# The first mixture of experts on sorted tokens: routes and scatter in the self-attention, tiles of 512 rows with their expert loaded by register, gather in the next stage

## The chip, the cores and the metric

The kernel runs on one core of a Trainium2 chip. Its time is the device time of one execution in microseconds (us); smaller is better. PE is TensorE, DVE VectorE, ACT ScalarE, POOL GpSimd, SP SyncE, which here only issues DMAs.

## The reference

x holds 32 batches of 128 tokens of width 128. Four blocks are added to it in turn:

```python
x = x + L0_xattn(layernorm(x), ctx)      # 16 heads, differential, 120 context rows
x = x + L0_ffn(layernorm(x))             # below
x = x + L1_xattn(layernorm(x), ctx)      # 16 heads, 120 context rows
x = x + L1_ffn(layernorm(x))             # 4 layers, 4 experts, 2 per token
...
# L0_ffn: causal attention of 16 heads, then 8 experts, 2 per token, F = 512
h = layernorm(x + attn(x) @ w_o, g1, b1)
topv, topi = top_k(softmax(h @ wg), 2)
w = one_hot(topi) * topv / topv.sum()
y = gelu(h @ w1[e] + bb1[e]) @ w2[e] + bb2[e]     # tanh form, every expert e
return layernorm(h + sum_e w[e] * y[e], g2, b2)
```

The sum over e has two terms that aren't zero for each token.

## The kernel before

The program is five stages that follow each other: the cross-attention xa0 (32 loops of one batch), the self-attention sa (16 loops of two batches), the mixture m0, the cross-attention xa1 (16 loops of two batches) and the mixture m1 (four layers). x (`X`) and h (`H`) stay on chip. At the end of a stage its semaphores are cleared, so nothing of the next one starts before.

In each stage every engine has its own program, written by hand: a loop over p whose pieces work on tiles p+3, p+2, ... p-2, so that heads of later tiles lie among the tail of earlier ones. Order on an engine is the order of those lines, and nothing but semaphores ties the engines to each other. In `attention` the loops stand at L310 (POOL), L372 (ACT), L520 (DVE) and L682 (PE). PE writes scores into two banks (`psA`), DVE takes the maxima out of them (`head_max`, L423), ACT the exponentials, POOL spreads keys and queries (L280, L289) and adds the output bias (L272). head_stats on DVE (L402, L406), two small operations on POOL (L264, L266) and head_norm on DVE (L415) give the layernorm.

`mixture` (L717) is dense in m0: the tokens stand in 8 chunks of 512, and each of the 8 experts is applied to each chunk, 64 steps. The chosen experts' weights, zero for the others, are multiplied into an expert's output (`m_gs`, sent through memory by SP to reach all partitions) and POOL adds the outputs up (L956). A step has 4 groups of W1 and 4 groups of W2, each of three matmuls of 512 columns, since a float32 operand is split into a high and a low float32r part (HI*HI, LO*HI, HI*LO; `three_passes`, L1273 to L1275): 24 matmuls. The W2 groups of a step are those of the expert before, so that ACT's two gelus (L1042, L1044) and DVE's low part (L1146) have a group's time:

```python
for f in range(FT):
    if g < G:
        after(pe, h_ready, FT * (g - 1) + f + 1)
        three_passes(psR[:, f, :], ...)              # W1 of expert g
    if g > 0:
        pe.wait_ge(hlo_ready, FT * i + f + 1)
        mm = three_passes(psY[:, i % 2, :], ...)     # W2 of expert i = g - 1
```

The weights of m0 are read, split and kept on chip within the stage (SP L865, L866).

## Time and profile before

| | |
|---|---|
| median of 3 runs | 2178.43 us (2177.63 to 2179.65) |
| profiled execution | 2177.24 us |
| its span | 2175.5 us |
| PE busy in the span | 2046.0 us (94%) |
| DVE, ACT, POOL busy | 1655.7, 1458.4, 976.2 us |
| moved by DMA | 76.18 MB, mean 35 GB/s |

The span is the time from the first to the last instruction; 1.7 us of the execution lie outside it. Busy shares are means over five stages with different limits, so they are read stage by stage below.

### The profile page before, as it was taken

The numbers are of one execution on the slowest core, as the hardware profiler recorded it, in microseconds if no ns is written. First come the engines' busy times: TensorE is split into PE (matmuls) and PEld (weight loads), VectorE is DVE, ScalarE is ACT, GpSimd is POOL, SyncE is SP. The second block draws the span as 40 slices with busy tenths as digits, with TensorE's granted clock in tenths as the row PEclk, the third lists the DMA queues.
The fourth block names the chain that finished last, engine by engine and source line by source line (L and its number), as shares of the span: only waits on it lengthen the run. The fifth ranks groups of instructions, "written<-read, shape, count | busy, mean of one in ns | idle before, by whom it ended". The sixth has DMA issues, their size and how long they took to land. (4 is left out here: it accounts for less than half of the span.)

```text
span 2175.5 us, 41999 instructions
## 1 busy us (share of the span) xinstructions
PE 2046.0 (94%) x14624; PEld 1447.7 (67%) x14624; DVE 1655.7 (76%) x3905; ACT 1458.4 (67%) x2669; POOL 976.2 (45%) x1120
## 2 busy tenths in 40 slices
PE   6999999899995999999789996999999999999998
PEld 3555555344443788888546665778877887787776
DVE  4888886577764888888669975777877787787775
ACT  2666665244443888888636653877877887788886
POOL 3444442244431244544445532664466446544443
PEclk9999999699997999999879996999999999999999
DMA  2000000000002211111100002211121112111111
GB/s 58 7 7 8 8 8 2 15 2 2 2 2 72 68 45 45 47 47 48 32 20 13 11 2 70 59 49 40 50 62 55 46 51 61 50 40 40 49 50 58
DMA packets 63904, 76.18 MB, mean 35 GB/s; under 512 B 8848, under 2 KB 34448, under 8 KB 63696
## 3 DMA queue, kind: packets, MB, share of 16 engines
q1 hardware_dynamic: 63696, 73.50, 11.4%
q8 instruction: 119, 1.95, 0.4%
q14 instruction: 89, 0.73, 0.1%
HBM read 70.99 MB, written 2.49 MB: 34 GB/s over the span
## 5 line engine op out<-in xcount | busy, mean ns | idle before, releaser
L1146 DVE TENSOR_TENSOR m_hp<-m_h,m_hp 128x512 fp32r<-128x512 f32 x768 | 625.9, 831 | 226.6 <-ACT m_hp L1044 221.8
L956 POOL TENSOR_TENSOR m_yT<-m_yT,m_yg 128x512 f32<-128x512 f32 x152 | 242.2, 1593 | 484.8 <-DVE m_yg L1159 484.8
L1042 ACT ACTIVATE m_h<-m_psR,m_b1f 128x512 f32<-128x512 f32 x512 | 355.6, 694 | 154.5 <-PE m_psR L1275 124.1
L1044 ACT ACTIVATE m_hp<-m_psR,m_b1f 128x512 fp32r<-128x512 f32 x512 | 352.6, 689 | 0.0
L1273 PE MATMUL m_psR<-m_xe,m_ws 128*128 128x512 f32 x768 | 316.6, 412 | 0.0
L361 ACT ACTIVATE xa_E<-xa_psB 120x512 f32<-120x512 f32 x384 | 208.5, 595 | 145.9 <-PE xa_psB L613 145.9
L1273 PE MATMUL m_psY<-m_hp,m_ws 128*128 128x512 f32 x768 | 302.9, 394 | 2.3 <-DVE m_hp L1146 2.3
L1275 PE MATMUL m_psR<-m_xe,m_ws 128*128 128x512 f32 x768 | 304.3, 396 | 0.0
L1274 PE MATMUL m_psR<-m_xe,m_ws 128*128 128x512 f32 x768 | 303.3, 395 | 0.0
L1275 PE MATMUL m_psY<-m_hp,m_ws 128*128 128x512 f32 x768 | 302.9, 394 | 0.0
L1274 PE MATMUL m_psY<-m_hp,m_ws 128*128 128x512 f32 x768 | 300.7, 392 | 0.0
L423 DVE TENSOR_REDUCE xa_M<-xa_psA 128x4 f32<-128x480 f32 x384 | 233.4, 649 | 38.5 <-PE xa_psA L587 34.3
L587 PE MATMUL xa_psA<-xa_Kbd,xa_QK 32*128 32x480 f32 x768 | 230.1, 645 | 1.1 <-DVE xa_M L423 0.6
L604 PE MATMUL xa_psB<-xa_Qbd,xa_QK 32*120 32x512 f32 x768 | 223.8, 645 | 0.1
L1042 ACT ACTIVATE m_h<-m_psR,m_b 128x512 f32<-128x512 f32 x256 | 177.1, 692 | 47.0 <-PE m_psR L1275 20.6
L280 POOL TENSOR_TENSOR xa_Kbd<-xa_QK,xa_mask 128x480 f32<-128x480 f32 x96 | 94.7, 987 | 215.0 <-ACT xa_QK L342 215.0
L1044 ACT ACTIVATE m_hp<-m_psR,m_b 128x512 fp32r<-128x512 f32 x256 | 175.2, 684 | 0.0
L1273 PEld LDWEIGHTS m_psY<-m_hp,m_ws 128*128 128x128 f32 x768 | 143.9, 187 | 37.5 <-issue 2.4
L1275 PEld LDWEIGHTS m_psR<-m_xe,m_ws 128*128 128x128 f32 x768 | 144.9, 189 | 33.9
L1274 PEld LDWEIGHTS m_psY<-m_hp,m_ws 128*128 128x128 f32 x768 | 144.5, 188 | 34.4
L1275 PEld LDWEIGHTS m_psY<-m_hp,m_ws 128*128 128x128 f32 x768 | 144.3, 188 | 33.6
L1274 PEld LDWEIGHTS m_psR<-m_xe,m_ws 128*128 128x128 f32 x768 | 146.0, 190 | 27.5
(201 smaller groups left out, 3693.2 us busy)
## 6 DMA issues: line engine op xcount, KB each, us to landing
m_gs<-m_gd SPq DMA_DIRECT2D x192, 256.0 KB, 3.3
m_raw<-in_m_w SPq DMA_DIRECT2D x48, 256.0 KB, 3.8
out_x<-X SPq DMA_DIRECT2D x8, 256.0 KB, 3.8
xa_cx<-in_ctx SPq DMA_DIRECT2D x32, 60.0 KB, 1.8
xa_cx<-in_ctx SPq DMA_DIRECT2D x16, 120.0 KB, 2.3
xa_wT<-in_xa_w SPq DMA_DIRECT2D x2, 256.0 KB, 2.8
m_gd<-m_gT SPq DMA_DIRECT2D x32, 8.0 KB
X<-in_x SPq DMA_DIRECT2D x1, 256.0 KB, 2.9
```

The lines of the kernel that those rows point to most:

```text
L280: nc.gpsimd.tensor_tensor(Kbd[:, n % 2, k, :, :], QK[:, n % 3, o:o + S].unsqueeze(1).to_broadcast([P, 4, S]), mask[:, j:j + 4].unsqueeze(2 ...
L361: nc.scalar.activation(E[0:S, 2 * (rnd % 2) + a, :], psB[0:S, a, :], ACT.Exp).then_inc(e_ready, 1)
L423: nc.vector.tensor_reduce(M[:, rnd // 2, 4 * r:4 * r + 4], psA[:, a, 0:4 * S].rearrange("t (j s) -> t j s", j=4), AX.X, ALU.max, negate=Tr ...
L587: mm = nc.tensor.matmul(psA[:, a, 0:4 * S], QK[mine, n % 3, o:o + P], Kbd[mine, n % 2, k, :, :], start=True, stop=not causal)
L604: nc.tensor.matmul(psB[0:S, a, :], QK[mine, n % 3, o:o + S], Qbd[mine, n % 2, k, :, :], start=True, stop=False)
L956: tt(yT[:, k % 2, :], yT[:, k % 2, :], yg[:, e % 2, :], ALU.add).then_inc(y_summed, 1)
L1042: nc.scalar.activation(h32[:, f, :], psR[:, f, :], GELU, bias=bias)
L1044: nc.scalar.activation(hp[:, g % 2, HI, f, :], psR[:, f, :], GELU, bias=bias).then_inc(h_ready, 1)
L1146: nc.vector.tensor_tensor(hp[:, g % 2, LO, f, :], h32[:, f, :], hp[:, g % 2, HI, f, :], ALU.subtract).then_inc(hlo_ready, 1)
L1273: nc.tensor.matmul(out, stationary(HI), moving(HI), start=start, stop=False)
L1274: nc.tensor.matmul(out, stationary(LO), moving(HI), start=False, stop=False)
L1275: return nc.tensor.matmul(out, stationary(HI), moving(LO), start=False, stop=stop)
```

## The change

Nothing changes in m1. In the other four stages:

- xa0 gets side work (`prep`). SP reads the 16 weight halves of m0 (8 experts, W1 and W2), POOL splits each into high and low part, SP stores them as one block of 128x2056 for each expert in memory (`parts8`), the biases beside them, and writes zeros over the whole array of sorted rows (`rows`): 71 blocks of 512 rows, 256 KB each.
- sa gets `route`, three loops behind the tile's own h: PE turns h and multiplies it with the router's weights, DVE takes the first and second largest logit (`route_pick`), PE counts with a triangular matrix how many rows of the tile go to each expert before each token, DVE makes a row number from it for each of a token's two experts (`route_place`), and POOL scatters the tile's rows of h to these places in `rows` by indirect DMA (four to a loop). The stage's loop runs to N+5 and not to N+2. POOL also adds the second layernorm's bias b2 to X.
- m0 is `experts`, a loop of T = 23 tiles of 512 rows, all of one expert each. From the counts DVE makes a table with the expert and the block of each tile; SP reads it into a register (`value_load`) and loads the block of rows (256 KB, two buffers) and the expert's weights (1.05 MB, four buffers) from the address that results. PE turns the rows (four transposes), makes the 24 matmuls, turns the output back (four more), and SP stores it in the place of the rows. No POOL work is left in the stage.
- xa1 gets `merge`, from three loops earlier (FIRST = -6): POOL gathers the two outputs of each token by indirect DMA (four to a loop), DVE sums them with their weights and makes the layernorm's statistics and its product, POOL scales and adds to X. head_stats of a tile waits for it.

```diff
...
+            def load_part(i):
+                m, which = i // 2, i % 2
+                after(sp, part_ready, i - 1)
+                to = raw[:, i % 2, :]
+                src = prep["w2" if which else "w1"][m]
+                sp.dma_start(to.rearrange("p (t m) -> p t m", m=P) if which else to,
+                             src.rearrange("(t p) m -> p t m", p=P) if which else src).then_inc(raw_in[i % 2], 16)
...
+            def store_part(i):
+                m, which = i // 2, i % 2
+                sp.wait_ge(part_ready, i + 1)
+                sp.dma_start(prep["to"][m, :, 2 * BANK * which:2 * BANK * which + 2 * BANK],
+                             parts[:, i % 2, :, :].rearrange("p k f -> p (k f)").bitcast(F32)).then_inc(part_out[i % 2], 16)
...
+            def blank_rows(n):
+                whole = prep["rows"].shape[0]
+                sp.wait_ge(blank_ready, 1)
+                for i in range(whole * (n - 2) // (N - 2), whole * (n - 1) // (N - 2)):
+                    sp.dma_start(prep["rows"][i], blank[:, :]).then_inc(blanked, 16)
...
+            def split_part(i):
+                pool.wait_ge(raw_in[i % 2], 16 * (i // 2 + 1))
+                after(pool, part_out[i % 2], 16 * (i // 2))
+                src, to = raw[:, i % 2, :], parts[:, i % 2, :, :]
+                nc.gpsimd.tensor_tensor(to[:, 0, :], src, env.zero[:, 0:1].to_broadcast([P, BANK]),
+                                        ALU.add).then_inc(part_high, 1)
+                pool.wait_ge(part_high, i + 1)
+                nc.gpsimd.tensor_tensor(to[:, 1, :], src, to[:, 0, :], ALU.subtract).then_inc(part_ready, 1)
...
+            def scatter(n):
+                pool.wait_ge(pos_ready, n + 1)
+                for k in range(nb):
+                    for c in range(2):
+                        b = nb * n + k
+                        nc.gpsimd.indirect_dma_start(route["to"], bass.IndirectOffsetOnAxis(ap=env.pos[:, b, c:c + 1], axis=0),
+                                                     H[:, b, :], None).then_inc(env.scattered, 16)
...
+            def gather(n):
+                after(pool, y_merged, n - 1)
+                for k in range(nb):
+                    for c in range(2):
+                        b = nb * n + k
+                        nc.gpsimd.indirect_dma_start(ya[:, n % 2, k, c, :], None, merge["from"],
+                                                     bass.IndirectOffsetOnAxis(ap=env.pos[:, b, c:c + 1], axis=0)
+                                                     ).then_inc(y_in[n % 2], 16)
...
+            def merge_add(n):
+                pool.wait_ge(zm_ready, n + 1)
+                x = X[:, nb * n:nb * n + nb, :]
+                chain.link(nc.gpsimd.tensor_tensor(zm[:, :, :], zm[:, :, :], gm[:, :].unsqueeze(1).to_broadcast([P, nb, P]),
+                                                   ALU.mult))
+                nc.gpsimd.tensor_tensor(x, x, zm[:, :, :], ALU.add).then_inc(x_merged, 1)
...
+            for p in range(FIRST, LAST):
+                if merge and has(p + 6):
+                    gather(p + 6)
...
+            def route_pick(n):
+                link, tt = chain.link, nc.vector.tensor_tensor
+                dve.wait_ge(lg_ready, n + 1)
+                for src, top, mine in ((lg, m1, k1), (l2, m2, k2)):
+                    if src is l2:
+                        link(nc.vector.scalar_tensor_tensor(l2[:, :, :], k1[:, :, :], 3.0 * NEG, lg[:, :, :],
+                                                            ALU.mult, ALU.add))
+                    link(nc.vector.tensor_reduce(top[:, :], src[:, :, :], AX.X, ALU.max))
+                    link(tt(t1[:, :, :], src[:, :, :], top[:, :].unsqueeze(2).to_broadcast([P, nb, R8]), ALU.is_ge))
+                    link(tt(t1[:, :, :], t1[:, :, :], rank[:, :].unsqueeze(1).to_broadcast([P, nb, R8]), ALU.mult))
+                    link(nc.vector.tensor_reduce(r1[:, :], t1[:, :, :], AX.X, ALU.max))
+                    link(tt(mine[:, :, :], t1[:, :, :], r1[:, :].unsqueeze(2).to_broadcast([P, nb, R8]), ALU.is_equal))
+                tt(gap[:, :], m2[:, :], m1[:, :], ALU.subtract).then_inc(gap_ready, 1)
+                after(dve, prefix_full, n)
+                tt(kb[:, :, :], k1[:, :, :], k2[:, :, :], ALU.add).then_inc(picked, 1)
...
+            def route_place(n):
+                link, tt = chain.link, nc.vector.tensor_tensor
+                dve.wait_ge(prefix_full, n + 1)
+                dve.wait_ge(hT_ready, min(n + 2, N))
+                at = QW + 2 * nb * R8
+                link(tt(rk[:, :, :], psT[:, at:at + nb * R8].rearrange("t (j e) -> t j e", e=R8),
+                        env.base[:, :].unsqueeze(1).to_broadcast([P, nb, R8]), ALU.add))
+                link(tt(env.base[:, :], env.base[:, :], psT[:, at + nb * R8:at + nb * R8 + R8], ALU.add))
+                mm = nc.vector.memset(env.scratch[:, :], 0.0)
+                mm.then_inc(prefix_read, 1)
+                for c, mine in ((0, k1), (1, k2)):
...
+            def merge_sum(n):
+                link = chain.link
+                dve.wait_ge(y_in[n % 2], 64 * (n // 2 + 1))
+                after(dve, x_merged, n)
+                for k in range(nb):
+                    b = nb * n + k
+                    mm = nc.vector.scalar_tensor_tensor(zm[:, k, :], ya[:, n % 2, k, 0, :], env.wab[:, 0, b:b + 1], H[:, b, :],
+                                                        ALU.mult, ALU.add)
+                link(mm)
+                for k in range(nb):
+                    b = nb * n + k
+                    mm = nc.vector.scalar_tensor_tensor(zm[:, k, :], ya[:, n % 2, k, 1, :], env.wab[:, 1, b:b + 1],
+                                                        zm[:, k, :], ALU.mult, ALU.add)
+                mm.then_inc(y_merged, 1)
...
-                if has(p + 3) and p > -3:
+                if has(p + 3) and (p > -3 or merge):
                     head_stats(p + 3)
+                if merge and has(p + 5):
+                    merge_sum(p + 5)
+                if route and has(p - 4):
+                    route_place(p - 4)
...
+            def route_turn(n):
+                if has(n):
+                    pe.wait_ge(h_done, n + 1)
+                pe.wait_ge(nmT_ready, min(2 * (n + 4), 2 * N))
+                after(pe, x_done, min(n + 2, N))
+                after(pe, lg_ready, min(n, N))
+                if has(n - 1):
+                    pe.wait_ge(picked, n)
...
+            def load_rows(t):
+                after(sp, x_turned, t - 1)
+                sp.dma_start(xin[:, t % 2, :, :].rearrange("p j c -> p (j c)"),
+                             d["rows"][bass.ds(place(t), 1), :, :].rearrange("o p c -> p (o c)")).then_inc(x_in[t % 2], 16)
...
+            def load_weights(t):
+                after(sp, yT_ready, t - WB + 1)
+                e = sp.value_load(table[0:1, 0, t:t + 1], min_val=0, max_val=E - 1)
+                sp.dma_start(ws[:, t % WB, :].bitcast(F32),
+                             d["w"][bass.ds(e, 1), :, :].rearrange("o p c -> p (o c)")).then_inc(w_in[t % WB], 16)
...
+            def store_rows(t):
+                sp.wait_ge(yr_ready, t + 1)
+                sp.dma_start(d["rows"][bass.ds(place(t), 1), :, :].rearrange("o p c -> p (o c)"),
+                             yr[:, t % 2, :]).then_inc(y_out[t % 2], 16)
...
+            load_rows(0)
+            load_weights(0)
+            load_rows(1)
+            for t in range(1, WB):
+                load_weights(t)
+            for t in range(T):
+                if t + 2 < T:
+                    load_rows(t + 2)
+                if t + WB < T:
+                    load_weights(t + WB)
+                store_rows(t)
...
+            def gelus(t, f):
+                bias = ws[:, t % WB, 4 * BANK + f:4 * BANK + f + 1].bitcast(F32)
+                act.wait_ge(r_full, FT * t + f + 1)
+                after(act, hlo_ready, FT * (t - 1) + f + 1)
+                nc.scalar.activation(h32[:, f, :], psR[:, f, :], ACT.Gelu_apprx_tanh, bias=bias)
+                after(act, tile_done, t - 1)
+                nc.scalar.activation(hp[:, t % 2, HI, f, :], psR[:, f, :], ACT.Gelu_apprx_tanh,
+                                     bias=bias).then_inc(h_ready, 1)
...
+            low_part(0)
+            for t in range(T + 1):
+                for f in range(FT):
+                    if t < T:
+                        hidden_low(t, f)
+                    if f == 1 and t > 1:
+                        outputs_read(t - 2)
+                    if f == 3 and t + 1 < T:
+                        low_part(t + 1)
+                if t > 0:
+                    outputs_biased(t - 1)
+            outputs_read(T - 1)
...
+            def rows_turned(t):
+                pe.wait_ge(x_in[t % 2], 16 * (t // 2 + 1))
+                after(pe, xlo_ready, t)
+                for j in range(CB):
+                    mm = nc.tensor.transpose(psX[:, P * j:P * j + P], xin[:, t % 2, j, :], ident[:, :])
+                mm.then_inc(x_turned, 1)
...
+            def back(t):
+                pe.wait_ge(yT_ready, t + 1)
+                after(pe, yr_ready, t)
+                for j in range(CB):
+                    mm = nc.tensor.transpose(psZ[:, P * j:P * j + P], yT[:, t % 2, P * j:P * j + P], ident[:, :])
+                mm.then_inc(y_turned, 1)
...
+            def step(t):
+                if t < T:
+                    pe.wait_ge(w_in[t % WB], 16 * (t // WB + 1))
+                    pe.wait_ge(xhi_ready, t + 1)
+                    pe.wait_ge(xlo_ready, t + 1)
+                for f in range(FT):
+                    if t < T:
+                        after(pe, h_ready, FT * (t - 1) + f + 1)
+                        w1 = part(t, 0)
+                        three_passes(psR[:, f, :], lambda k: w1(k, f), lambda k: xe[:, t % 2, k, :], True,
+                                     True).then_inc(r_full, 1)
+                    if t > 0:
+                        i = t - 1
+                        w2 = part(i, 2 * BANK)
+                        if f == 0:
+                            after(pe, yT_ready, i - 1)
+                        pe.wait_ge(hlo_ready, FT * i + f + 1)
+                        mm = three_passes(psY[:, i % 2, :], lambda k: w2(k, f), lambda k: hp[:, i % 2, k, f, :], f == 0,
+                                          f == FT - 1)
+                    if f == 0 and t > 1:
+                        back(t - 2)
+                    if f == 1 and t + 1 < T:
+                        rows_turned(t + 1)
+                if t > 0:
+                    mm.then_inc(tile_done, 1)
...
+        experts(nc, env, "m0", E8, T8, dict(rows=rows, w=parts8, lay=a["c_lay8"]))
...
```

SP's order in m0 before, as it starts on the second chunk (`m_raw` is a raw weight, `m_gd` the weights of the tokens in memory, `m_gs` the same on all partitions):

```order
L877 DMA m_gs<-m_gd 128x512
L865 DMA m_raw<-in_m_w 128x512
L866 DMA m_raw<-in_m_w 128x4x128
L877 DMA m_gs<-m_gd 128x512 x4
L871 DMA m_gd<-m_gT 8x512
L877 DMA m_gs<-m_gd 128x512 x8
L871 DMA m_gd<-m_gT 8x512
```

SP's order in the loop of tiles now, with what each waits for (`m_yr` is a tile's output turned back, `m_xin` a tile's rows, `m_ws` an expert's weights; ISA rows are register arithmetic):

```order
L1761 TENSOR_LOAD m_table [waits m0_yr_ready]
L1761 ISA x2
L1776 ISA
L1776 DMA rows<-m_yr 128x512
L1761 TENSOR_LOAD m_table [waits m0_x_turned]
L1761 ISA x2
L1765 ISA
L1765 DMA m_xin<-rows 128x512
L1770 TENSOR_LOAD m_table [waits m0_yT_ready]
L1770 ISA x2
L1771 ISA
L1771 DMA m_ws<-parts 128x2056
```

The store of a tile's output now stands ahead of the load of the rows of the tile three later, on the same engine.

DVE's order in the middle of a loop of sa before, from the statistics of a later tile to its norm:

```order
L402 BN_STATS sa_stats<-X 128x6 x2
L43 MEMSET scratch 128x1
L406 BN_AGGR sa_mv<-sa_stats 128x2 x2
L441 RECIPROCAL sa_rec<-sa_psO 128x16
L446 TENSOR_TENSOR sa_att<-sa_psO,sa_rec 128x128
L423 TENSOR_REDUCE sa_M<-sa_psA 128x4 x2
L415 TENSOR_SCALAR H<-X,sa_mv,sa_rstd 128x128 x2
```

The same place now, from the end of those statistics (`route_place`, L729 to L741):

```order
L736 TENSOR_REDUCE sa_pf<-sa_t 128x2
L737 CAST pos<-sa_pf 128x4
L739 TENSOR_SCALAR sa_gap<-sa_ew 128x2
L740 RECIPROCAL wab<-sa_gap 128x2
L741 TENSOR_TENSOR wab<-wab,sa_ew 128x2
L640 RECIPROCAL sa_rec<-sa_psO 128x16
L645 TENSOR_TENSOR sa_att<-sa_psO,sa_rec 128x128
L622 TENSOR_REDUCE sa_M<-sa_psA 128x4 x2
```

Eleven operations have come in ahead of the maxima of the third group, of which the last five are shown; thirteen more (`route_pick`) stand behind the maxima of the fourth.

POOL's order in a loop of xa1 before, from the queries' spreading to the bias:

```order
L272 TENSOR_TENSOR X<-X,xa_bo 128x256
L289 TENSOR_TENSOR xa_Qbd<-xa_QK,xa_mask 128x512 x2
L295 TENSOR_TENSOR xa_veps<-xa_mv,eps 128x2
L297 TENSOR_TENSOR xa_rstd<-xa_veps,minus_half 128x2
L280 TENSOR_TENSOR xa_Kbd<-xa_QK,xa_mask 128x480
L264 TENSOR_TENSOR xa_veps<-xa_mv,eps 128x2
L266 TENSOR_TENSOR xa_rstd<-xa_veps,minus_half 128x2
L280 TENSOR_TENSOR xa_Kbd<-xa_QK,xa_mask 128x480
L272 TENSOR_TENSOR X<-X,xa_bo 128x256
```

And now, with the gathers at the loop's start:

```order
L401 DMA xa_ya<-rows,pos 128x128 x4
L452 TENSOR_TENSOR xa_Qbd<-xa_QK,xa_mask 128x512 x2
L458 TENSOR_TENSOR xa_veps<-xa_mv,eps 128x2
L460 TENSOR_TENSOR xa_rstd<-xa_veps,minus_half 128x2
L407 TENSOR_TENSOR xa_veps<-xa_mv,eps 128x2
L408 TENSOR_TENSOR xa_rstd<-xa_veps,minus_half 128x2
L443 TENSOR_TENSOR xa_Kbd<-xa_QK,xa_mask 128x480
L421 TENSOR_TENSOR xa_veps<-xa_mv,eps 128x2
L423 TENSOR_TENSOR xa_rstd<-xa_veps,minus_half 128x2
L443 TENSOR_TENSOR xa_Kbd<-xa_QK,xa_mask 128x480
L429 TENSOR_TENSOR X<-X,xa_bo 128x256
L415 TENSOR_TENSOR xa_zm<-xa_zm,xa_gm 128x256
```

Four indirect DMAs, two small operations and two additions (the second, L417, follows) have come into the loop; none went.

## Rows read from the trace of the kernel before

**Rows 1.** Busy time of each engine in one window of each changed stage.
```profile
core 0: us, PE busy (x) PEld busy (x) DVE busy (x) ACT busy (x) POOL busy (x), PEclk, DMA share, GB/s
24.00:374.00 350.00, 349.72 (x3700) 201.50 (x3698) 295.59 (x749) 216.01 (x504) 157.55 (x215) 1.00 0.02 7
404.00:660.00 256.00, 255.66 (x2627) 118.70 (x2628) 175.81 (x481) 108.76 (x232) 105.62 (x144) 0.98 0.01 2
700.00:1040.00 340.00, 337.27 (x1526) 272.96 (x1525) 285.93 (x508) 299.11 (x485) 139.72 (x114) 1.00 0.18 53
1098.00:1300.00 202.00, 200.47 (x2429) 130.08 (x2430) 166.27 (x493) 119.06 (x253) 99.42 (x137) 0.95 0.03 9
```

**Rows 2.** Timeline at stage borders: start, length (us), engine, line, operation, count [idle before].
```profile
676.53 1.09 PE L1236 MATMUL m_psH<-ident,H 128*128 128x128 f32 x4 [6.45 <-PEq L64]
...
1081.97 1.26 POOL L977 TENSOR_TENSOR X<-X,m_z 128x512 f32<-128x512 f32 x1
...
1085.47 0.48 DVE L402 BATCH_NORM_STATS2 xa_stats<-X 128x6 f32<-128x128 f32 x2 [6.26 <-PEq L64]
...
1094.56 0.66 PE L556 MATMUL xa_psS<-ident,xa_xn 128*128 128x128 f32 x2 [19.92 <-DVE xa_xn L415]
```

**Rows 3.** Timeline of PE in m0's steady state.
```profile
900.08 0.40 PE L1273 MATMUL m_psR<-m_xe,m_ws 128*128 128x512 f32 x1
...
901.46 0.95 PE L1246 MATMUL m_psH<-m_rw,m_xT 128*128 128x8 f32 x8
```

**Rows 4.** Timeline of PE at m0's start.
```profile
694.99 0.63 PE L1274 MATMUL m_psR<-m_xe,m_ws 128*128 128x512 f32 x1
695.42 0.63 PE L1275 MATMUL m_psR<-m_xe,m_ws 128*128 128x512 f32 x1
```

**Rows 5.** Timeline of ACT and DVE late in m0.
```profile
1066.90 0.69 ACT L1042 ACTIVATE m_h<-m_psR,m_b 128x512 f32<-128x512 f32 x1
1067.49 0.68 ACT L1044 ACTIVATE m_hp<-m_psR,m_b 128x512 fp32r<-128x512 f32 x1
1068.20 0.69 DVE L1146 TENSOR_TENSOR m_hp<-m_h,m_hp 128x512 fp32r<-128x512 f32 x1 [0.38 <-ACT m_hp L1044]
```

**Rows 6.** Groups by line, DVE in m0: count, busy us, mean ns, idle before.
```profile
L1142 DVE COPY m_gT<-m_psH 8x512 f32<-8x512 f32 x7 | 4.7, 672 | 0.0
```

**Rows 7.** Busy time in short windows, with the granted clock (PEclk) and GB/s.
```profile
16.00:18.00 2.00, 1.26 (x5) 0.90 (x6) 0.44 (x4) 0.38 (x1) 0.46 (x1) 1.00 1.06 292
...
666.00:668.00 2.00, 0.10 (x1) 0.10 (x2) 1.06 (x4) 0.00 (x0) 1.28 (x2) 1.00 0.00 0
668.00:670.00 2.00, 1.48 (x6) 1.03 (x6) 0.42 (x1) 0.00 (x0) 0.81 (x2) 0.67 0.00 0
...
1116.00:1118.00 2.00, 2.00 (x17) 1.57 (x17) 0.60 (x2) 1.60 (x4) 0.00 (x0) 0.50 0.00 0
```

**Rows 8.** DMA issues by form: KB each, median us from issue to landing.
```profile
X<-in_x SPq DMA_DIRECT2D x1, 256.0 KB, 2.9
```

**Rows 9.** Timeline of SP's queue at m0's start.
```profile
676.48 0.33 SPq L865 DMA_DIRECT2D m_raw<-in_m_w  x1
```

**Rows 10.** Timeline of PE in sa, one loop apart.
```profile
508.71 0.70 PE L587 MATMUL sa_psA<-sa_Kbd,sa_QK 32*128 32x512 f32 x2
...
524.74 0.70 PE L587 MATMUL sa_psA<-sa_Kbd,sa_QK 32*128 32x512 f32 x2
```

**Rows 11.** Timeline of DVE in m1, first and eleventh of small chained operations.
```profile
1326.74 0.17 DVE L1132 TENSOR_REDUCE m_m<-m_lg 128x4 f32<-128x16 f32 x1
...
1328.82 0.17 DVE L1136 TENSOR_TENSOR m_k<-m_t,m_r 128x16 f32<-128x16 f32 x1
```

**Rows 12.** Timeline of DVE in xa1, one loop apart.
```profile
1202.36 1.19 DVE L423 TENSOR_REDUCE xa_M<-xa_psA 128x4 f32<-128x480 f32 x2
...
1214.30 1.19 DVE L423 TENSOR_REDUCE xa_M<-xa_psA 128x4 f32<-128x480 f32 x2
```

**Rows 13.** Groups by line, POOL in xa1.
```profile
L272 POOL TENSOR_TENSOR X<-X,xa_bo 128x256 f32<-128x256 f32 x15 | 10.9, 729 | 6.3 <-DVE xa_xn L415 6.3
L266 POOL TENSOR_TENSOR xa_rstd<-xa_veps,minus_half 128x2 f32<-128x2 f32 x15 | 10.5, 700 | 1.2
```

More of the change, by code:

```diff
@@ L17 @@
 F32R = mybir.dt.float32r
+I32 = mybir.dt.int32
 ALU = mybir.AluOpType
@@ L375, in _ @@
                     maxima(p, 1)
+                if route and has(p - 4):
+                    route_exp(p - 4)
                 if has(p + 2):
@@ L383, in _ @@
                     projections(p + 2)
+                if route and has(p - 3):
+                    route_turned(p - 3)
                 if has(p):
```

371 lines of the change are left out of this document (356 added, 15 removed).

## Prediction, before the run

> **What bounds the kernel now.** I read first the busy time of each engine per stage [rows 1]: TensorE is busy 349.72 of 350 us in the first cross-attention (xa0), 255.66 of 256 in the self-attention (sa), 337.27 of 340 in the mixture (m0) and 200.47 of 202 in the second cross-attention (xa1). So TensorE sets the time everywhere, and the granted clock is 0.95 to 1.00. Then I read where stages end [rows 2]: m0 runs from 676.53 to 1081.97 + 1.26 = 1083.23, that is 406.7 us for 64 expert steps of 24 matmuls. In its steady state six matmuls take 901.46 - 900.08 = 1.38 us, 0.23 each [rows 3]. The dense mixture is a TensorE stage without gaps; what replaces it has 23 x 24 = 552 big matmuls and not 1536. At TensorE's pace that alone would save (1536 - 552) x 0.23 = 226 us. The question is what waits come in.
>
> **m0 becomes a loop of 23 tiles.** In the new order of SP's instructions, the rows of tile s+3 are loaded only after the rows of tile s are stored. That store waits for outputs_read(s), which VectorE does in loop s+2 behind hidden_low(s+2,1), and which needs back(s), in TensorE's step s+2. But TensorE turns the rows of s+3 in that same step s+2, behind its second group. So TensorE must wait in each step for: gelu, hidden_low, copy, store issue, row load, landing. I walk through one period at half clock, where matmuls start 695.42 - 694.99 = 0.43 apart and end 0.63 after they start [rows 4], and four transposes take 1.09 (676.53 in [rows 2]):
> W1 group 0 starts at 0, W2 group 0 at 1.28, back at 2.55, W1 group 1 at 3.3 to 3.6, full at 4.8. The two gelus start 0.59 apart and the second takes 0.68 [rows 5]: 1.27, so 6.1; hidden_low 0.69 [rows 5] gives 6.8; outputs_read 0.67, as the copy out of PSUM [rows 6], gives 7.4. SP then does two register loads with arithmetic and two DMA issues. An issue takes 0.33 [rows 9], I take 0.4. No row shows a register load from SBUF; below it is bounded by one issue (0.33), above by a whole landing of 2.9 [rows 8]. I take 0.7, near the issue, because it moves four bytes. So store issued at 8.5, row load issued at 9.2 to 9.6; a 256 KB load lands after 2.9 [rows 8]: Z = 12.1 to 12.5, and I take 12.1. TensorE has been idle since 5.9. Then turn 0.7 (its last result a little later), W1 group 2 full at Z+2.2, its gelus to 3.45, the high part of the new rows behind them to 4.0, group 3 full at 4.75, gelus to 6.0, hidden_low to 6.75, low_part of the next tile to 7.4. The next step waits for that low part. Period: 12.1 + 7.4 = **19.5 us**.
> At full clock the same walk gives Z = 10.15 and 5.8 behind it: 16.0. Two register loads lie on the path: at 0.33 each the half-clock period is 18.8, at 2.9 each 23.9. The Trainium skill, "DMA: Bandwidth & Descriptors", Latency and other measured facts, gives a `tensor_load` a floor of about 600 ns; by it, as an estimate, the tile would be 19.3 and the sum 2319, and no row here shows one.
> Which clock: granted clock was 1.00 while TensorE was busy 0.10 of 2.00 us at 666 to 668, fell to 0.67 in the next two, and stood at 0.50 at 1116 to 1118, with TensorE busy 2.00 of 2.00, some 20 us after a stage's start [rows 7]. A loop that is idle 6 us in every tile and again some 3 us at the low part has such near-idle stretches every tile, so I take 0.50. The Trainium skill, "TensorE: Matmul & The Clock Gate", Part 1 (HAM oscillation), tells of the same thing in a loop that waits for a DMA in each tile: the clock falls in every wait and is paid for in every tile. By that rule the tile is the one of 19.5, without it the one of 16.0; the rows of this stage change agree with it, and no row of the kernel before shows a loop with such a wait.
> Start: table in (2.9), 14 small VectorE operations of 0.2 [rows 11], SP's register loads and first issues, weights of 1.05 MB (a window moved 292 GB/s [rows 7], so 3.6 plus the start of the transfer, about 5): 13.8, then steps 0 and 1 of 9 to 10 each: 33. Steps 2 to 21: 20 x 19.5 = 390. The last two, back, read, store, landing: 15. Together 438, against 406.7: **+31** (at full clock -39).
>
> **sa.** A loop of two batches takes 524.74 - 508.71 = 16.03 [rows 10]; VectorE is busy 175.81 of 256, 11.0 in each loop. route adds 25 VectorE operations; ten chained ones take 1328.82 - 1326.74 = 2.08 [rows 11], so 25 x 0.21 = 5.2: 16.2 of work in 16.03, in a queue that also hands TensorE its maxima. TensorE gets two transposes, two logit and five small matmuls, 1.15 us. The loop is TensorE's 16.03 + 1.15 at best (below nothing is excluded, since nothing is taken out of the stage) and 16.03 + 5.2 at worst, if all chained operations stand in the way. I take +2.0, near the low end, because VectorE waits about 5 us a loop now; 13 loops (of 16, three are ramp): 26. At the end three more loops run with no attention beside them: turn, copy, logits, pick, prefix, place 7.7, scatter 4 on POOL and their landing: +16. Start +2. **+44** (30 to 75).
>
> **xa1.** A loop takes 1214.30 - 1202.36 = 11.94 [rows 12] and VectorE is busy 166.27 of 202 [rows 1], 9.8 in each loop. merge adds eight 128-wide operations at 0.24 (two statistics took 0.48 [rows 2]) and about five of 0.2: 2.8, and they are in front of the maxima. POOL, busy 99.42 of 202, 5.9 a loop, gets two additions of 0.73 [rows 13], two small ones (0.70 for the longer [rows 13], together 0.9) and four gathers. What an indirect DMA costs POOL, no row shows: at least an issue, 0.33 [rows 9], at most a landing, 2.9 [rows 8]; I take 1.3, between them, nearest to two of POOL's 0.73 additions, since its rows are addressed one by one. POOL has then 5.9 + 2.4 + 5.2 = 13.5 a loop, VectorE 12.6 plus its waits: both past 11.94. +2.8 x 11.5 loops: 32. Start: TensorE's first work is at 1094.56, 9.1 us after the stage's [rows 2]; now three loops of gathers stand on POOL ahead of the first head_rstd (3 x 5.2, landing, sums, norm, addition): +36. **+68** (43 to 150).
>
> **xa0.** POOL is busy 157.55 of 350 and takes 32 splits of about 1.4, 45 us; SP issues 71 zero rows of 256 KB and 32 part transfers while moving 7 GB/s [rows 1]. TensorE stays the bound: **+3** (0 to 15, for context loads behind queued transfers).
>
> **Sum:** 3 + 44 + 31 + 68 = 146. The profiled execution took 2177.24, 1.2 below the median of 2178.43; 2177.24 + 146 = 2323.
>
> **Rivals.**
> R1, other side: row loads hidden. If the store's chain ended before TensorE asks for the rows, a tile would cost TensorE's own work: 24 x 0.23 = 5.5, eight transposes 1.1, the low-part wait 3.0, 9.6. m0 = 33 + 20 x 9.6 + 15 = 240, -167: 2177 + 115 - 167 = 2125. The whole change is even where a tile takes 19.5 - 146 / 20 = 12.2; below that it is faster. For: 226 us of matmuls are gone, and nothing else in m0 is long. Against: on SP each row load stands behind a store that needs the same step's transposes.
> R2: the clock stays full, 16.0 a tile: 2323 - 70 = 2253. For: TensorE is busy nearly half of the time, and the 666 to 668 row still has 1.00.
> R3: an indirect DMA holds POOL for 2.6, near its bound: POOL 8.3 + 10.4 = 18.7 a loop in xa1, +6.8 x 11.5 = 78 and not 32, start 36 + 12 x 1.3 = 52, and sa's tail and loops some 25 more: +87, 2410.
> That it doesn't do what it says can be left out: T = 23 is a constant, so all 23 tiles run whatever the routes.
>
> **How the numbers follow.** Forecast (2270 to 2370) 0.52; R2 (2200 to 2270) 0.20; R3 (2370 to 2460) 0.15; R1 (under 2170) 0.10; elsewhere 0.03. The range takes the forecast, R2 and the lower half of R3: 2190 to 2440. A difference of 0.2% is about what a measurement can tell; faster is R1 and 0.03 more, 0.13; within 0.2% 0.02; slower 0.85.
>
> **What would show it.** Right: m0's tiles some 19 us apart at a granted clock near 0.5, TensorE waiting for xin from SP's row load; a longer start in xa1 with POOL issuing gathers; sa loops near 18. Wrong: tiles under 12.2 apart; TensorE's wait ended by weights or by VectorE instead; a gather that holds POOL well under or over 1.3; an xa0 whose TensorE waits for context.

## The result and the profile after

The changed kernel takes 2324.74 us in the median (2320.5 to 2325.76); the kernel before, on the same chip, 2179.04. The ratio is 1.0664 (95% interval 1.0645 to 1.0682): slower, 1.7 us beside the forecast of 2323. The sum was close, its parts were not, as the stages show. Each is counted from its first DMA issue or statistics to the next stage's, in the profiled executions (spans 2175.5 and 2318.7 us), with the differences beside the prediction's terms:

| stage | before | after | difference | forecast |
|---|---|---|---|---|
| xa0 | 382.7 | 386.4 | +3.7 | +3 |
| sa | 293.8 | 342.8 | +49 | +44 |
| m0 | 409.0 | 394.2 | -15 | +31 |
| xa1 | 228.6 | 332.9 | +104 | +68 |
| m1 | 861.5 | 862.5 | +1 | 0 |

The busy time of each engine in one window of each stage, after (columns as in [rows 1]):

```profile
core 0: us, PE busy (x) PEld busy (x) DVE busy (x) ACT busy (x) POOL busy (x), PEclk, DMA share, GB/s
24.00:374.00 350.00, 349.71 (x3667) 200.29 (x3665) 298.23 (x745) 214.30 (x501) 193.64 (x247) 1.00 0.27 92
535.20:606.40 71.20, 70.20 (x729) 35.09 (x726) 55.91 (x232) 29.69 (x69) 47.74 (x62) 1.00 0.05 17
745.00:1105.00 360.00, 181.30 (x680) 136.96 (x678) 98.61 (x150) 121.12 (x197) 0.00 (x0) 0.79 0.26 92
1170.00:1430.00 260.00, 225.28 (x2329) 141.60 (x2328) 206.82 (x625) 113.39 (x240) 169.24 (x227) 0.81 0.07 18
```

The 49 of sa is some 5 to 7 us too small for like against like (last section). TensorE is still without gaps in xa0, in spite of 92 GB/s of zeros and weights beside it, and nearly so in four loops of sa (70.20 of 71.20). In m0 it is busy half of the time, in xa1 87%, and in both the granted clock has fallen to about 0.8.

One tile of m0, in the timeline of TensorE, VectorE and SP's queue:

```profile
918.09 0.47 PE L1884 MATMUL m_psR<-m_xe,m_ws 128*128 128x512 f32 x1 [2.18 <-DVE m_xe L1828]
...
928.02 1.11 PE L1892 MATMUL m_psX<-ident,m_xin 128*128 128x128 f32 x4 [6.47 <-DMA m_xin<-rows]
...
929.36 0.63 PE L1885 MATMUL m_psR<-m_xe,m_ws 128*128 128x512 f32 x1
...
935.15 0.47 PE L1884 MATMUL m_psR<-m_xe,m_ws 128*128 128x512 f32 x1 [2.19 <-DVE m_xe L1828]
...
937.54 0.39 PE L1886 MATMUL m_psR<-m_xe,m_ws 128*128 128x512 f32 x1
...
939.87 0.68 DVE L1844 COPY m_yr<-m_psZ 128x512 f32<-128x512 f32 x1
941.35 0.36 SPq L1776 DMA_DIRECT2D rows<-m_yr  x1
942.48 0.34 SPq L1765 DMA_DIRECT2D m_xin<-rows  x1
945.18 1.11 PE L1892 MATMUL m_psX<-ident,m_xin 128*128 128x128 f32 x4 [6.55 <-DMA m_xin<-rows]
```

A tile takes 935.15 - 918.09 = 17.06 us. TensorE waits 6.5 for the rows and 2.2 for the low part, in each tile. The chain of the forecast is there step by step: output copied at 939.87, stored at 941.35, rows issued at 942.48, landed at 945.18. But the first part of a tile, up to the turn of the rows, runs at full clock (matmuls of 0.39; 10.0 us with the wait), and only behind the long wait do the matmuls take 0.63.

### The profile page after: what moved, and what is told of

It reads as the page before. It is cut to its first block and busy times, and to the rows that moved or that the text cites. A ratio compares the mean times of both kernels' runs of the same rounds, so it can differ in the third digit from the quotient of the medians.

```text
span 2318.7 us, 40727 instructions
## 1 busy us (share of the span) xinstructions
PE 1920.8 (83%) x13840; PEld 1327.1 (57%) x13840; DVE 1540.7 (66%) x4088; ACT 1261.3 (54%) x2372; POOL 1021.6 (44%) x1225
## 3 DMA queue, kind: packets, MB, share of 16 engines
q1 hardware_dynamic: 78144, 120.00, 16.1%
## 5 line engine op out<-in xcount | busy, mean ns | idle before, releaser
L1475 DVE TENSOR_TENSOR m_hp<-m_h,m_hp 128x512 fp32r<-128x512 f32 x512 | 404.7, 800 | 175.2 <-ACT m_hp L1373 171.9
L1285 POOL TENSOR_TENSOR m_yT<-m_yT,m_yg 128x512 f32<-128x512 f32 x96 | 145.9, 1520 | 267.0 <-DVE m_yg L1488 267.0
L401 POOL DMA_INDIRECT xa_ya<-rows,pos x64 | 62.0, 969 | 428.2 <-DMA xa_gm<-in_m_g 411.0
L1832 DVE TENSOR_TENSOR m_hp<-m_h,m_hp 128x512 fp32r<-128x512 f32 x92 | 63.7, 692 | 269.5 <-ACT m_hp L1808 269.4
L1602 PE MATMUL m_psR<-m_xe,m_ws 128*128 128x512 f32 x512 | 212.8, 416 | 0.0
L1604 PE MATMUL m_psR<-m_xe,m_ws 128*128 128x512 f32 x512 | 203.3, 397 | 0.0
L1602 PE MATMUL m_psY<-m_hp,m_ws 128*128 128x512 f32 x512 | 202.3, 395 | 0.0
L1603 PE MATMUL m_psR<-m_xe,m_ws 128*128 128x512 f32 x512 | 202.2, 395 | 0.0
L1604 PE MATMUL m_psY<-m_hp,m_ws 128*128 128x512 f32 x512 | 201.4, 393 | 0.0
L1603 PE MATMUL m_psY<-m_hp,m_ws 128*128 128x512 f32 x512 | 200.9, 392 | 0.0
L1806 ACT ACTIVATE m_h<-m_psR,m_ws 128x512 f32<-128x512 f32 x92 | 63.4, 689 | 244.5 <-PE m_psR L1886 243.1
L1892 PE MATMUL m_psX<-ident,m_xin 128*128 128x128 f32 x92 | 25.1, 427 | 154.6 <-DMA m_xin<-rows 154.6
L898 PEld LDWEIGHTS xa_psB<-xa_nMT,xa_selm 32*120 32x120 bf16 x1536 | 88.9, 136 | 104.0 <-issue 94.3
L544 ACT ACTIVATE sa_E<-sa_psB 128x512 f32<-128x512 f32 x128 | 69.5, 595 | 125.0 <-PE sa_psB L904 125.0
L931 PE MATMUL xa_psO<-xa_E,xa_Va 120*32 120x256 f32 (+1 forms) x2048 | 128.5, 348 | 0.0
```

The lines of the kernel that those rows point to most:

```text
L544: nc.scalar.activation(E[0:S, 2 * (rnd % 2) + a, :], psB[0:S, a, :], ACT.Exp).then_inc(e_ready, 1)
L931: mm = nc.tensor.matmul(psO[QUAD * j:QUAD * j + QUAD, k, o:o + w], Va[0:S, n % 3, h, :], E[0:S, 2 * (rnd % 2) + a, w * i:w * i + w], start ...
L1285: tt(yT[:, k % 2, :], yT[:, k % 2, :], yg[:, e % 2, :], ALU.add).then_inc(y_summed, 1)
L1475: nc.vector.tensor_tensor(hp[:, g % 2, LO, f, :], h32[:, f, :], hp[:, g % 2, HI, f, :], ALU.subtract).then_inc(hlo_ready, 1)
L1602: nc.tensor.matmul(out, stationary(HI), moving(HI), start=start, stop=False)
L1603: nc.tensor.matmul(out, stationary(LO), moving(HI), start=False, stop=False)
```

## Experiments

### m0: the row load ahead of the store

```diff
             for t in range(1, WB):
                 load_weights(t)
+            load_rows(2)
             for t in range(T):
-                if t + 2 < T:
-                    load_rows(t + 2)
+                if t + 3 < T:
+                    load_rows(t + 3)
```

> Only the order on SP in the loop of tiles changes: the rows of tile t+3 are loaded ahead of the store of tile t. Theory (the store ahead of the row load makes TensorE's wait of 6.5 us in each tile): that wait goes, the clock stays at 1.00, and a tile takes about 9.6 us (24 matmuls of 0.23, eight transposes, the low-part wait of 2.2) and not 17.1; 20 x 7.5 = 150 off, about 2175. Rival (the wait has another cause behind it, such as 1.05 MB of weights per tile or ACT's chain): a tile stays above 13, over 2240.

Measured: 2184.72 us, ratio to the kernel before 1.0041 (1.0029 to 1.0053); m0 goes from 394 to 259.5 us. The timeline of TensorE:

```profile
896.22 0.47 PE L1885 MATMUL m_psR<-m_xe,m_ws 128*128 128x512 f32 x1 [2.43 <-DVE m_xe L1829]
...
905.36 0.47 PE L1885 MATMUL m_psR<-m_xe,m_ws 128*128 128x512 f32 x1 [2.42 <-DVE m_xe L1829]
...
910.23 0.60 PE L1893 MATMUL m_psX<-ident,m_xin 128*128 128x128 f32 x4
...
916.14 0.75 PE L1885 MATMUL m_psR<-m_xe,m_ws 128*128 128x512 f32 x1 [2.53 <-DVE m_xe L1829]
```

The turn of the rows (L1893) has no wait in front of it any more. A tile takes 9.1 to 10.8 us, 10.35 in the mean, a little more than the 9.6 expected: in 16 of 20 tiles six matmuls behind the low-part wait run slowly (the one at 916.14 takes 0.75), and such a tile takes 10.5 to 10.8. In the other four none does, and they take 9.1, as the first tile shown, 905.36 - 896.22 = 9.14. One moved load takes 135 us out of the stage: the order on SP was the cause of the wait.

### m0: the low part earlier, alone and with the row load

```diff
                 for f in range(FT):
+                    if f == 3 and t + 1 < T:
+                        low_part(t + 1)
                     if t < T:
                         hidden_low(t, f)
                     if f == 1 and t > 1:
                         outputs_read(t - 2)
-                    if f == 3 and t + 1 < T:
-                        low_part(t + 1)
```

> Only DVE's order changes: the low part of the next tile's rows ahead of the low part of the fourth hidden group. Theory (the low-part wait of 2.2 us lies in the ring that sets the tile): a tile gets 1.6 to 2.2 shorter, 32 to 44 off, 2281 to 2293. Rival (the row wait takes it up): within 8 of 2324.

Measured: 2294.26 us (ratio 1.0546, 1.0523 to 1.0569), m0 365.8: 28 us less, a little under the range, and far from the rival. The wait for the rows stays 6.5 us, and the low-part wait falls to 0.6 or nothing. A tile gets only 1.1 us shorter by it (15.95 in the mean and not 17.1), about half of the wait: in two tiles of three TensorE now waits up to 0.7 in front of the turn of the output, and about eight matmuls of a tile run slowly, not five. So the low-part wait lay in the ring, but not all of it came back.

> The row load ahead of the store on SP, and the low part of the next rows ahead of the fourth hidden low part on DVE. Theory (the two waits, 6.5 and 2.2 us, are all that TensorE waits for in a tile, and the half-clock stretch behind each goes with them): a tile takes 24 x 0.23 + eight transposes 1.1 + 0.5 = 7.2 us at a clock of 1.00, against 10.5 with the row load alone: 20 x 3.3 = 66 off 2185, about 2119. Rival (ACT's gelus or the 1.5 MB that each tile moves become the bound): a tile stays above 9, over 2150.

Measured, with both edits: 2126.24 us, ratio 0.9764 (0.9749 to 0.9779), m0 198.3. TensorE's timeline and a window of 140 us (columns as above):

```profile
838.74 0.47 PE L1885 MATMUL m_psR<-m_xe,m_ws 128*128 128x512 f32 x1 [0.80 <-DVE m_xe L1829]
...
842.12 0.60 PE L1893 MATMUL m_psX<-ident,m_xin 128*128 128x128 f32 x4
...
846.31 0.48 PE L1885 MATMUL m_psR<-m_xe,m_ws 128*128 128x512 f32 x1 [0.80 <-DVE m_xe L1829]
```
```profile
760.00:900.00 140.00, 124.98 (x589) 94.61 (x588) 85.28 (x129) 100.83 (x167) 0.00 (x0) 1.00 0.60 202
```

A tile takes 846.31 - 838.74 = 7.57 us, with a wait of 0.8 left and a clock of 1.00; 202 GB/s flow beside it and hold nothing up. So the sorted mixture itself is worth 210 us of the 409 of the dense one; what the change lost there was the order of two steps on two engines that do no matmul.

### m0: TensorE kept busy through the row wait

```diff
             def rows_turned(t):
-                pe.wait_ge(x_in[t % 2], 16 * (t // 2 + 1))
                 after(pe, xlo_ready, t)
+                if t > 1:
+                    for j in range(24):
+                        nc.tensor.matmul(psX[:, :], ws[:, (t - 1) % WB, 0:P], ws[:, (t - 1) % WB, 0:BANK], start=True, stop=True)
+                pe.wait_ge(x_in[t % 2], 16 * (t // 2 + 1))
```

> 24 matmuls with no use (0.23 each, 5.6 us) fill TensorE's wait for the rows. Theory (the idle wait lets the clock fall, and the half of the tile behind it runs at half clock): that half goes from 7.1 to 5.8 us, 20 x 1.3 = 26 off, about 2298, granted clock near 1.00 in the loop. Rival (the clock has another cause, or the filling holds up the turn of the rows): 2324 or more.

Measured: 2326.79 us (1.0686, 1.0661 to 1.071), m0 398.0: nothing gained.

```profile
893.11 0.47 PE L1884 MATMUL m_psR<-m_xe,m_ws 128*128 128x512 f32 x1 [2.43 <-DVE m_xe L1828]
...
909.02 0.47 PE L1884 MATMUL m_psR<-m_xe,m_ws 128*128 128x512 f32 x1 [2.48 <-DVE m_xe L1828]
...
913.92 5.60 PE L1892 MATMUL m_psX<-m_ws 128*128 128x512 f32 x24
920.55 0.66 PE L1895 MATMUL m_psX<-ident,m_xin 128*128 128x128 f32 x4 [1.03 <-DMA m_xin<-rows]
...
921.52 0.40 PE L1886 MATMUL m_psR<-m_xe,m_ws 128*128 128x512 f32 x1
...
926.45 0.65 PE L1884 MATMUL m_psR<-m_xe,m_ws 128*128 128x512 f32 x1 [2.45 <-DVE m_xe L1828]
926.90 0.63 PE L1885 MATMUL m_psR<-m_xe,m_ws 128*128 128x512 f32 x1
```

The filling does what it was meant to: it ends 1.0 us before the rows land, and the matmuls behind the turn take 0.40 and not 0.63. But now, in 16 of 20 tiles, matmuls behind the 2.45 us of the low-part wait take 0.63, in the part of the tile that was fast before. The slow stretch has moved from one side of the tile to the other: those tiles take 17.1 to 17.5, as 926.45 - 909.02 = 17.43, and the mean is 17.0. The other four have no slow matmul and take 15.9 to 16.2, as 909.02 - 893.11 = 15.91. So the theory is half right: the idle wait does decide which matmuls run slowly, a tile without slow ones is the 1.3 us shorter that was expected, and with the other wait there, most tiles pay once either way. Why four of 20 escape stays open.

### xa1: who makes the loop long

After the change a loop of xa1 takes 15.9 to 19.4 us, 18.0 in the mean, and not 11.94 [rows 12]. TensorE's first operation of ten loops apart, then one loop in windows of 2 us, and the waits in it, in the timelines of TensorE, VectorE and POOL:

```profile
1190.04 0.63 PE L841 MATMUL xa_psS<-ident,xa_xn 128*128 128x128 f32 x2
...
1370.15 0.39 PE L841 MATMUL xa_psS<-ident,xa_xn 128*128 128x128 f32 x2
```
```profile
1265.00:1267.00 2.00, 2.00 (x36) 1.22 (x28) 1.23 (x4) 1.55 (x4) 1.47 (x3) 1.00 0.00 0
1267.00:1269.00 2.00, 0.23 (x3) 0.04 (x1) 1.92 (x10) 1.02 (x3) 0.00 (x0) 1.00 0.02 4
1269.00:1271.00 2.00, 0.59 (x2) 0.29 (x2) 1.81 (x11) 0.00 (x0) 1.02 (x3) 0.55 0.00 0
1271.00:1273.00 2.00, 2.00 (x9) 1.33 (x10) 0.70 (x2) 0.00 (x0) 1.92 (x4) 0.50 0.00 0
1273.00:1275.00 2.00, 2.00 (x27) 1.07 (x22) 2.00 (x5) 0.87 (x2) 1.42 (x2) 0.50 0.00 0
1275.00:1277.00 2.00, 2.00 (x17) 1.66 (x17) 1.93 (x6) 0.50 (x2) 1.50 (x3) 0.75 0.00 0
```
```profile
1270.41 0.69 PE L958 MATMUL xa_psT<-ident,xa_att 128*128 128x128 f32 x2 [3.18 <-DVE xa_att L645]
```
```profile
1267.78 0.58 DVE L750 SCALAR_TENSOR_TENSOR xa_zm<-xa_ya,wab,H 128x128 f32<-128x128 f32 x2
...
1270.07 0.29 DVE L645 TENSOR_TENSOR xa_att<-xa_psO,xa_rec 128x128 f32<-128x128 f32 x1
```
```profile
1269.90 0.20 POOL L407 TENSOR_TENSOR xa_veps<-xa_mv,eps 128x2 f32<-128x2 f32 x1 [3.35 <-DVE xa_mv L765]
```

TensorE waits 3.18 us for the attention's output (L645), which VectorE makes behind the merge's sums (from L750 on); then it works some 5 us at 0.50. POOL meanwhile stands 3.35 us in front of the statistics of the same sums, with the keys queued behind. First POOL's wait was taken away:

```diff
-                if merge and has(p + 5):
-                    merge_rstd(p + 5)
                 if has(p + 2):
                     keys(p + 2, 0)
                 if has(p + 3):
                     head_rstd(p + 3)
                 if has(p + 2):
                     keys(p + 2, 1)
+                if merge and has(p + 5):
+                    merge_rstd(p + 5)
```

> Only POOL's order in xa1 changes: the merge's two rstd operations behind the two spreadings of keys and the head's rstd. Theory (POOL, in order, stands 3.35 us a loop in front of the merge's statistics while TensorE's keys queue behind): a loop goes from 17.7 to about 14.5, ten or eleven loops, 30 to 35 off, 2290 to 2295. Rival (the sum of POOL's and DVE's work sets the loop and the wait moves on): over 2312.

Measured: 2314.75 us (1.0626, 1.0598 to 1.0654), xa1 322.6, a loop 17.0 in the mean. The rival was nearer: POOL's wait went, and POOL waits 1.6 a loop for the keys' projection instead. Then VectorE's order as well:

```diff
-                if merge and has(p + 5):
-                    merge_sum(p + 5)
                 if route and has(p - 4):
                     route_place(p - 4)
                 if has(p - 1):
                     tail_att(p - 1, 1)
+                if merge and has(p + 5):
+                    merge_sum(p + 5)
```

> xa1 alone: POOL's merge rstd behind the keys (as in xa1_rstd_late), and on DVE the merge's sums behind the second half of the attention's output. Theory (TensorE's wait of 1.3 to 3.2 us a loop for that output, which stands behind the sums, lets the clock fall to 0.50 and costs half of a loop's excess): a loop goes from 16.8 to 13.5 at a clock near 1.00, some ten loops, 33 off 2315, about 2282. Rival (POOL's 13.5 us of work with its own waits sets the loop): a loop stays above 16, over 2305.

Measured: 2314.19 us (1.0626, 1.0608 to 1.0644), xa1 322.5, a loop 17.0: no gain, and the theory fell. The timelines of TensorE and POOL show where the wait went:

```profile
1272.14 0.97 POOL L443 TENSOR_TENSOR xa_Kbd<-xa_QK,xa_mask 128x480 f32<-128x480 f32 x1
...
1273.75 1.64 PE L872 MATMUL xa_psA<-xa_Kbd,xa_QK 32*128 32x480 f32 x2 [1.77 <-DVE xa_M L622]
```

It no longer waits for the output, but for a bank of scores, which VectorE frees with the next maxima; the sums now stand in front of those. In both places that were tried, something that TensorE needs is behind VectorE's block of 2 us. But POOL's second spreading of keys, which the same matmuls take, ends at 1273.11 too: by these times some 1.1 of the 1.77 us would have stayed without VectorE's block. So this run doesn't tell VectorE's order from the rival, POOL's work, whose figures (loops above 16, over 2305) it met.

Next, parts were left out. One kernel without the gathers of xa1 (and the scatters of sa):

```diff
-                        nc.gpsimd.indirect_dma_start(ya[:, n % 2, k, c, :], None, merge["from"],
-                                                     bass.IndirectOffsetOnAxis(ap=env.pos[:, b, c:c + 1], axis=0)
-                                                     ).then_inc(y_in[n % 2], 16)
...
-                dve.wait_ge(y_in[n % 2], 64 * (n // 2 + 1))
```

> Leaves out the scatters of sa and the gathers of xa1 (their buffers are zeroed once), so sa's rows and xa1's sums are of zeros; all else runs. Theory (the gathers hold POOL 5.0 us a loop and so delay the rstd that DVE and TensorE wait for): xa1's loops go from 17.7 to 13 to 14 and its start is 15 us shorter; sa's loops don't change, since TensorE is busy there, and its end is 5 shorter: 60 to 65 off, about 2260. Rival (DVE's sums ahead of the attention's output set the loop by themselves): loops stay above 16.5, over 2290.

one without VectorE's operations of the merge:

```diff
-                mm.then_inc(y_merged, 1)
...
-                mm.then_inc(stats3_ready, 1)
+                nc.vector.memset(stats3[:, 0, 0:1], 0.0).then_inc(y_merged, 1)
+                nc.vector.memset(stats3[:, 0, 1:2], 0.0).then_inc(stats3_ready, 1)
```

> The changed kernel, but DVE's part of the merge in xa1 is left out (sums, statistics and norm; three one-element writes carry the semaphores, and what POOL adds is zero); gathers and POOL's operations stay. Theory (DVE's 2.8 us of sums, in order ahead of what TensorE waits for, set the loop as much as the gathers do): loops go from 17.7 to about 13.8, which is POOL's work, xa1 from 333 to some 292 us: about 2283. Rival (the gathers on POOL set the loop alone): loops stay above 16.5, over 2310.

and one without either (the edits of both, with sa's scatters kept):

> The changed kernel without the gathers and without DVE's sums, statistics and norm in xa1; POOL's two small operations and two additions of the merge stay, and what they add is zero. Theory (gathers cost xa1 45 us and sums 31, each by its own, and some 28 more hang on what is left): xa1 takes 333 - 76 = 257 us, loops 13.5, about 2249. Rival (each hides a part of the other, so that both gone frees more): loops back at about 12, xa1 near 240, about 2232.

| left out | us | ratio to before | xa1 | a loop |
|---|---|---|---|---|
| nothing | 2324.74 | 1.0664 (1.0645 to 1.0682) | 332.9 | 18.0 |
| gathers (and scatters) | 2267.93 | 1.0423 (1.0406 to 1.044) | 287.5 | 15.4 |
| sums, statistics, norm | 2295.37 | 1.0538 (1.0522 to 1.0554) | 302.0 | 15.5 |
| both | 2236.97 | 1.0271 (1.0242 to 1.0301) | 239.8 | 12.3 |

The gathers cost 45 us of xa1 and VectorE's operations 31, each left out by itself; both together 93. That is 17 more than their sum: the rival of the last run. Read the other way, from 239.8 up, the gathers alone add 62 us, VectorE's operations alone 48, and both 93: 17 us are paid as long as either is there. Neither rival of the first two, that one of them sets the loop by itself (over 16.5), holds, and neither do their theories (13 to 14): the loops lie between. With both gone, the window shows TensorE without gaps and at full clock, and 11 of the 104 us are left, some 8 of them in the longer start:

```profile
1190.00:1310.00 120.00, 118.99 (x1526) 76.94 (x1522) 102.47 (x355) 72.87 (x157) 84.06 (x125) 1.00 0.04 11
```

The kernel without gathers shows in sa how much the scatters are worth: 332.5 and not 342.8, all of it at the stage's end (74.5 us behind the last tile's first transpose and not 87.2, where 5 less was expected), since its loops are no shorter (18.1 and 17.8).

### All together

all_in_one joins m0_both and xa1_att_rstd, and moves the gathers:

```diff
+            if merge:
+                gather(0)
+                gather(1)
             pool.wait_ge(c_in, 16 * n_c)
...
-                if merge and has(p + 6):
-                    gather(p + 6)
                 if has(p + 1):
                     queries(p + 1, 0)
                     queries(p + 1, 1)
                 if norm and has(p - 2):
                     tail_rstd(p - 2)
+                if merge and has(p + 6) and p + 6 > 1:
+                    gather(p + 6)
```

> m0_both and xa1_att_rstd together, and in xa1 the first two tiles' gathers ahead of the waits for constants and the later ones behind the tail's rstd. Theory: m0's 205 us and xa1's 42 add up, and some 10 more come at xa1's start: 2325 - 205 - 42 - 10 = about 2068, 5% under the kernel before. Rival (freed POOL or DMA time collides elsewhere): over 2110.

Measured: 2109.82 us, ratio 0.9687 (0.9674 to 0.97). The two parts add up: m0 198.8, and xa1 313.5, which is 9 less than in xa1_att_rstd, from the gathers' place. The 33 us that the expectation wanted from xa1_att_rstd are missing here as they were there, and m0 gives 195 and not 205. The last kernel takes VectorE's block apart:

```diff
                 if has(p - 1):
                     tail_att(p - 1, 1)
-                if merge and has(p + 5):
-                    merge_sum(p + 5)
+                if merge and has(p + 5):
+                    merge_second(p + 5)
                 if has(p + 1):
                     head_max(p + 1, 2)
+                if merge and has(p + 5):
+                    merge_stats(p + 5)
```

(merge_sum, now only the first products, stands again where the changed kernel has it.)

> all_in_one, with DVE's sums of the merge in three pieces of 0.6 to 0.9 us: first products ahead of the attention's output, second behind it, statistics behind the third maxima. Theory (it is the block of 2.2 us in one piece, ahead of the maxima, that lets TensorE idle 1.1 to 1.8 us a loop and its clock fall): loops go from 16.4 to about 14.5 with a higher clock, 20 off 2110, about 2090. Rival (the sum of DVE's and POOL's work in their order sets the loop): within 8 of 2110.

Measured: 2098.36 us, ratio 0.9642 (0.9629 to 0.9656), xa1 304.6: 11 us less than all_in_one, half of what was expected, so neither the theory (20) nor the rival (within 8) is borne out. Loops take 14.1 to 17.9, 16.1 in the mean against 16.8 in all_in_one. It is the fastest of all, 3.6% under the kernel before, and xa1 still lies 76 us over what it took there.

## Why the prediction was right, point by point

**The sum held because two terms erred against each other.** m0 came out 46 us better than forecast, xa1 36 worse, sa 5 and xa0 and m1 about 1 each. Right were the direction of the whole, which sa and xa1 make, and the mechanism in m0, the two waits; m0's own sign was wrong (+31 forecast, -15 measured), and so was the way from work to time in xa1. With the error of m0 alone the sum would have been 2277, with that of xa1 alone 2359: both inside 2270 to 2370. That it came within 2 us is chance.

**m0.** The walk through one period was right in its order and in most of its steps: row wait 6.5 (forecast about 6), low-part wait 2.2 (about 3), start of the loop 33.8 us after the stage's (33), end 17 (15). Store issue to row issue took 1.13 us, of which the issue is 0.36, so a register load with its arithmetic is 0.77 (0.7 taken, 0.33 to 2.9 as bounds). The Trainium skill, "DMA: Bandwidth & Descriptors", Latency and other measured facts, has about 600 ns as the floor of a `tensor_load`; the 0.77 with arithmetic agrees. The term that was mis-sized is the clock. I took 0.50 for the whole tile: 19.5. In the trace the matmuls of the ten microseconds up to the turn run at full clock (10.0; my full-clock walk gave Z = 10.15) and part of those behind it at half (7.1; 5.8 at full and 7.4 at half clock): 17.1, between forecast and R2. 20 x 2.4 = 48 us is the error. In the tile shown above the granted clock is 0.50 at the end of the row wait and 1.00 in the low-part wait:

```profile
925.00:927.00 2.00, 0.00 (x0) 0.00 (x0) 0.00 (x0) 0.00 (x0) 0.00 (x0) 0.50 0.63 172
...
933.00:935.00 2.00, 0.00 (x0) 0.00 (x0) 1.40 (x3) 0.57 (x1) 0.00 (x0) 1.00 0.00 0
```

The Trainium skill, "TensorE: Matmul & The Clock Gate", Part 1 (HAM oscillation), tells of a loop whose long wait for a DMA lets the clock fall in every tile; the trace agrees for the wait of 6.5 us and does not show it for the one of 2.2, and only some of a tile's matmuls paid for it. m0_warm shows that filling the longer wait moves the slow stretch to the shorter one, and its tiles without slow matmuls take 15.9 to 16.2, R2's 16.0. The half-clock row that I put some 20 us after a stage's start lies 31 us after it, 21 after TensorE's first work; nothing hangs on it.

**sa.** The loop grew from 16.03 to 17.80 (four loops in 606.40 - 535.20 = 71.20), +1.77 against +2.0, but for another reason than the one I gave: TensorE is busy 70.20 of those 71.20, so its own added work (1.5 a loop, not 1.15; the logits take four matmuls and not two) is nearly all of it, and VectorE's 25 operations cost almost nothing, though it is now busy 14.0 a loop. The end was sized too low: from the last tile's first transpose to the next stage 87.2 us against 52.4, +35, of which some 5 are loops; I had 16. In the three extra loops TensorE waits up to 3.75 us for the pick, with little of the attention left beside it; at the very end it is POOL that finishes last, with eight scatters in a row from 710.40 to 720.21, and the last pick lies beside them:

```profile
706.93 0.17 PE L976 MATMUL sa_psT<-sa_kb,sa_tri 128*128 128x8 bf16 x1 [3.75 <-DVE sa_kb L721]
...
719.25 0.96 POOL L392 DMA_INDIRECT rows<-H,pos  x1 [0.30 <-issue]
```

The +49 itself is too small for like against like: the profile of the kernel before has the slower early loop of the last section, that of the changed kernel the faster one. Against the profiles that have the slower one too, sa grew by 54 to 56, and the forecast of 44 was 10 to 12 short.

**xa1.** The price of a gather was right. The groups by line of POOL in the merge's loops:

```profile
L401 POOL DMA_INDIRECT xa_ya<-rows,pos x44 | 42.7, 971 | 11.8 <-issue 11.8
```

0.97 and some 0.27 of idle time in front of each: 1.24, against 1.3 taken, and R3's 2.6 is out. The start was also near (+28 to TensorE's first work, 36 forecast). What failed is the step from work to time in the loop: I added up each engine's busy time, found 13.5 on POOL and 12.6 on VectorE, and took a loop of 14.7. It took 18.0, and the loops brought some 77 us and not 32. POOL's 13.5 was right (12.5 busy and 1.1 between the gathers' issues). VectorE is busy 14.2: the 9.8 that I started from is the mean of a window with the stage's start in it, and ten loops of the kernel before alone give 10.9. Ten loops before and ten after, with the same work on TensorE (columns as above):

```profile
1152.68:1272.21 119.53, 119.53 (x1563) 80.14 (x1562) 108.57 (x331) 75.11 (x162) 64.23 (x90) 1.00 0.04 10
1190.04:1370.15 180.11, 150.96 (x1552) 95.92 (x1552) 142.13 (x429) 75.11 (x161) 124.95 (x167) 0.80 0.08 23
```

No engine is busy all the time. POOL waits for VectorE's statistics, VectorE for POOL's rstd, and TensorE, behind both, for more than 3 us, after which its clock falls. Of the 6.1 us that a loop grew by, TensorE is idle for 2.9, and for 3.1 it is busy longer with the same matmuls at a granted clock of 0.80: a sum of busy times holds neither. That gathers and sums cause the growth is shown by leaving them out; which single wait between POOL and VectorE sets the loop is not, since both reorderings moved the wait and gained little.

**The rivals.** R1 named the right place: with the row load ahead of the store the tile comes near its 9.6, and with the low part moved too it falls to 7.57 and the kernel is faster than before. Its point of decision, 12.2 us a tile, was too generous: m0_rows_first, at 9.1 to 10.8, is 0.4% slower than the kernel before, since in its profile xa1 takes 36 us and sa 12 us more than that sum allowed. In the chances, slower adds up to 0.87 (0.52 + 0.20 + 0.15) and not to 0.85.

## What to carry to other kernels

An in-order DMA queue couples what stands on it: a store that waits for the end of a pipeline, put ahead of the load that feeds its start, turns a prefetch into a ring, and moving the load ahead of the store gave back 135 us here. Where several engines with in-order programs hand each other small results, the longest busy time is only a lower bound for the loop; look for the first operation that another engine needs behind each block that is added, and remember that a TensorE that has idled can be slow for some microseconds after (behind the waits of 3.2 and 6.5 us here, not behind those of 0.8). Before judging an algorithmic saving by its total, take the stages apart: with both edits the sorted mixture saves half of its stage, 210 us, and the preparing, routing and merging around it cost 157 as first built (4 + 49 + 104).
